# A two-layer hybrid block on eight cores: prologue order, 4 KB broadcast runs, and GpSimd's work behind XN

## Chip, cores and metric

One Trainium2 chip, eight cores, all running the same program; two cores share a batch element, compute its first layer twice over, and from the linear attention on each works on its own 128 tokens. No core talks to another. The metric is the device time of the slowest core in microseconds.

## The reference

For each of 4 batch elements x is 256 tokens by 256 features. Eight blocks are added to x one after the other, each fed with a layer norm of x.

```python
x = x + mamba(ln(x))       # 48 heads of 64, state 128, causal conv of 4 taps, silu, scan, rms norm, gate
x = x + experts(ln(x))     # 16 routed experts (top 4) and 4 shared ones, silu(x w1) * (x w3) @ w2
x = x + shift_scan(ln(x))  # token shift, gate, second norm, decayed scan over 64 states
x = x + experts(ln(x))     # the same weights again
x = x + linear_attn(ln(x)) # 16 heads with exponential decay
x = x + small_experts(ln(x))   # 8 experts, top 2
x = x + dilated_attn(ln(x))    # segments of 64, every second token
x = x + small_experts(ln(x))
# ln(x) = (x - mean) / sqrt(var + 1e-5), without weights
```

In the first block the scan is done in chunks of 128 tokens: with cum the running sum of dt * A of a head, y = ((C B^T) * exp(cum_t - cum_s) masked to s <= t) x, plus what comes from the state before.

## The kernel before

Tokens lie on partitions in two tiles of 128. All semaphores and the order of each engine's instructions are written by hand; SyncE issues all DMAs, on one queue, in program order.

**The prologue** loads x and the first weights, norms x (VectorE statistics, GpSimd's power for the reciprocal root, VectorE's XN), transposes XN on TensorE, evicts it on ScalarE into XT (`xt_out(0)`, scaled by COL), projects B, C and dt, and computes dt (tiles dtr, dta), dA and the running sums. ScalarE's program begins with eA = exp(A_log), from ROW, and then `xt_out(0)`. GpSimd splits XT into a high and a low float32r part (XH, XL), then the gate weights WZ (WZH, WZL), then subtracts for WXL. ScalarE copies the transposed sums to CUMT; SyncE stores them to the DRAM tensor `cum_rows`, waits, and reads them back broadcast to all 128 partitions.

**The mixer** runs 12 steps, n = 2g + c: six groups g of eight heads, two token tiles c. `load_decays(n)` brings RB (in the trace RBE), 8 heads x 128 sums for every partition, 512 KB. GpSimd in step n does the gate of step n - 1 (two multiplies, Y and G), in even steps `to_end` (XS), then `skip` (XD), in even steps `left_of_state` (H1), then `mask(n + 2)`, which adds the causal mask to RB, and in odd steps WZL. ScalarE takes the exponentials of the masked sums (`decay`), the high parts WXH and WZH, the tanh of conv and gate. VectorE multiplies M, does the conv taps of the next group, the two silus (L895), GTR, WXL, Y0, Y1, SZ and H1. SyncE's loop, for n from 2:

```python
for n in range(2, STEPS + 1):
    load_decays(n)     # waits for decay(n - 2); RB(2) waits for the fourth silu
    load_conv(g + 1) if c == 0 else load_heads(g + 1)   # WX / WZ and H0
    ...                # WO, and two experts of WU2, WD2
```

Nine transfers for later layers (KL, SM, WG, BD, W3, WO3, T3, GATE, SLOPE, 942 KB) stand between `load_decays(1)` and this loop; they are first read at the mixer's end (L477 on).

**The expert layers** take 20 experts; ScalarE makes the high parts UH and DH of each expert's weights, GpSimd the low parts UL (`weights_low`, L511) and DL (`down_low`, L517), TensorE three float32r matmuls for each product. Three experts are ahead in the ring.

**Norms between the layers**: `norm_scales(layer)` on GpSimd waits for VectorE's statistics and gives rstd; VectorE's L865 makes XN, two tiles; TensorE transposes them. GpSimd goes on at once: after layer 1's rstd with UL(1), UL(2), DL(0); after layer 2's with four masked decays (L522, for the linear attention) and the clearing of V5; after layer 4's with the clearing of EB7. In layer 2 VectorE goes on from XN with KEEP (L1095).

Of the kernel before, what the change touches and what calls it, by code (L numbers as in the profile page):

```python
# [14 lines left out]
FP32 = mybir.dt.float32  # L15
# [35 lines left out]
LH = 16  # L51
# [8 lines left out]
RING, DRING = 3, 4  # L60
# [21 lines left out]
def program(nc, x, consts, last_consts, rows, cols, wx, wz, wbcdt, wout, chan, state, inw, h0, small, w3, wo3, t3,  # L82
            wu2, wd2, wu6, bu6, wd6, wg6, bd6, w5, wo5, out):
    ctx = ExitStack()
    with ctx:
# [174 lines left out]
        av_in_psum = sem("av_in_psum")  # L260


        cum_rows = nc.dram_tensor("cum_rows", (NH, T), FP32, kind="Internal").ap()

        def heads(ap):
            return ap.rearrange("p (h d) -> p h d", h=GH)
# [40 lines left out]
        @block.sync  # L307
        def _(sp):
            def load_conv(g):
                if g >= 2:  # L310
                    sp.wait_ge(up_in_psum, GC * (g - 1))
                sp.dma_start(WX[:, g % 2, :, :], wx[g]).then_inc(wx_loaded[g % 2], 16)

            def load_heads(g):
                if g >= 2:
                    sp.wait_ge(wzl_ready, g - 1)
                sp.dma_start(WZ[:, g % 2, :, :], wz[g]).then_inc(wz_loaded[g % 2], 16)
                if g >= 2:
                    sp.wait_ge(h1_begun, g - 1)
                    sp.wait_ge(i_in_psum, NT * (g - 2) + 1)  # L320
                sp.dma_start(H0[:, g % 2, :], h0[g]).then_inc(h0_loaded[g % 2], 16)

            def load_out(g):
                if g >= 2:
                    sp.wait_ge(o_in_psum, NT * (g - 1))
                sp.dma_start(WO[:, g % 2, :, :], wout[g]).then_inc(wo_loaded[g % 2], 16)

            def load_decays(n):
                g, c = divmod(n, NT)
                if n == 2:  # L330
                    sp.wait_ge(xc_ready, GC)
                if n >= 3:
                    sp.wait_ge(decay_ready, n - 1)
                sp.dma_start(RB[:, n % 2, :, :], cum_rows[g * GH:g * GH + GH, c * P:c * P + P].partition_broadcast(P)
                             ).then_inc(rb_loaded[n % 2], 16)

            sp.dma_start(X[:, :, :], x.rearrange("(t p) d -> p t d", p=P)).then_inc(x_loaded, 16)
            sp.dma_start(K[:, :], consts).then_inc(consts_loaded, 16)
            sp.dma_start(WB[:, :, :], wbcdt).then_inc(wb_loaded, 16)
            sp.dma_start(COL[:, :, :], cols).then_inc(cols_loaded, 16)  # L340
            sp.dma_start(ROW[:, :], rows[0:3 * NH].partition_broadcast(P)).then_inc(rows_loaded, 16)
            load_conv(0)
            sp.dma_start(CH[:, :, :], chan).then_inc(chan_loaded, 16)
            sp.dma_start(STATE[:, :, :], state).then_inc(chan_loaded, 16)
            sp.dma_start(NW[:, :], inw).then_inc(chan_loaded, 16)
            load_heads(0)
            load_conv(1)
            load_out(0)
            load_heads(1)
            load_out(1)  # L350
            sp.wait_ge(cumt_ready, 1)
            sp.dma_start(cum_rows, CUMT[:, :]).then_inc(cumt_stored, 16)
            sp.wait_ge(cumt_stored, 16)
            load_decays(1)
            sp.dma_start(KL[:, :], last_consts).then_inc(small_loaded, 16)
            sp.dma_start(SM[:, :, :], small).then_inc(small_loaded, 16)
            sp.dma_start(WG[:, :], wg6).then_inc(small_loaded, 16)
            sp.dma_start(BD[:, :], bd6).then_inc(small_loaded, 16)
            sp.dma_start(W3[:, :, :], w3).then_inc(small_loaded, 16)
            sp.dma_start(WO3[:, :], wo3).then_inc(small_loaded, 16)  # L360
            sp.dma_start(T3[:, :], t3).then_inc(small_loaded, 16)
            sp.dma_start(GATE[:, 0, :], rows[3 * NH:3 * NH + D].partition_broadcast(P)).then_inc(small_loaded, 16)
            sp.dma_start(SLOPE[:, :], rows[3 * NH + D:3 * NH + D + LH].partition_broadcast(P)).then_inc(small_loaded, 16)

            for n in range(2, STEPS + 1):
                g, c = divmod(n, NT)
                if n < STEPS:
                    load_decays(n)
                if c == 0 and g + 1 < NG:
                    load_conv(g + 1)  # L370
                if c == 1 and g + 1 < NG:
                    load_heads(g + 1)
                if c == 0 and g >= 3:
                    load_out(g - 1)
                if n < STEPS:
                    q = n - 2
                    two = slice(2 * q, 2 * q + 2)
                    sp.dma_start(WU2[:, two, :], wu2[:, two, :]).then_inc(w2_loaded[q // 2], 16)
                    sp.dma_start(WD2[:, two, :], wd2[:, two, :]).then_inc(w2_loaded[q // 2], 16)
            sp.dma_start(BU6[:, :], bu6).then_inc(last_loaded, 16)  # L380
            sp.wait_ge(layer_done, 1)
            sp.dma_start(W5, w5).then_inc(last_loaded, 16)
            sp.dma_start(WO5, wo5).then_inc(last_loaded, 16)
            sp.dma_start(WU6, wu6).then_inc(last_loaded, 16)
            sp.dma_start(WD6, wd6).then_inc(last_loaded, 16)

            sp.wait_ge(layer_done, 8)
            own = out.rearrange("(r a) d -> a r d", a=2)
            for par in range(2):
                sp.dma_start(own[par], XO[64 * par:64 * par + 64, :]).then_inc(out_stored, 16)  # L390
            sp.wait_ge(out_stored, 2 * 16)

        @block.gpsimd
        def _(pool):
# [21 lines left out]
            chain.link(pool.tensor_copy(XH[:, :, :], XT[:, :, :]))  # L416
            pool.tensor_tensor(XL[:, :, :], XT[:, :, :], XH[:, :, :].bitcast(FP32), op=ALU.subtract)

            pool.wait_ge(wz_loaded[0], 16)
            chain.link(pool.tensor_copy(WZH[:, :, :], WZ[:, 0, :, :]))  # L420
            pool.tensor_tensor(WZL[:, :, :], WZ[:, 0, :, :], WZH[:, :, :].bitcast(FP32), op=ALU.subtract).then_inc(wzl_ready, 1)
# [58 lines left out]
                chain.link(pool.tensor_scalar(DMASK[:, :], dist, 0.0, None, ALU.is_ge))  # L480

            pool.wait_ge(rows_loaded, 16)
            mask(1)
            for n in range(STEPS):
                if 0 < n <= POOL_GATES:
                    gate(n - 1)
                if n % NT == 0:
                    to_end(n // NT)
                skip(n)
                if n % NT == 0:  # L490
                    left_of_state(n // NT)
                if n + 2 < STEPS - 1:
                    mask(n + 2)
                if n % NT == NT - 1 and n + 1 < STEPS:

                    g = (n + 1) // NT
                    pool.wait_ge(wzh_ready, g)
                    pool.tensor_tensor(WZL[:, :, :], WZ[:, g % 2, :, :], WZH[:, :, :].bitcast(FP32), op=ALU.subtract).then_inc(wzl_ready, 1)
                if n + 2 == STEPS - 1:
                    mask(n + 2)  # L500
                if n == STEPS - 2:
                    distances()
# [16 lines left out]
            def decays_masked(h):  # L519
# [2 lines left out]
                pool.tensor_tensor(DEC[:, h:h + 4, :], DEC[:, h:h + 4, :], DMASK[:, :].unsqueeze(1).to_broadcast([P, 4, P]),  # L522
                                   op=ALU.mult).then_inc(dec_ready, 1)

            weights_low(0)
            norm_scales(1).then_inc(rstd_ready, 1)
            for n in range(1, RING):
                weights_low(n)
            down_low(0)
            for s in range(2 * N2):  # L530
                if s + RING < 2 * N2:
                    weights_low(s + RING)
                if s + 1 < 2 * N2:
                    down_low(s + 1)
                if s == N2 - 1:

                    pool.wait_ge(gate_tanh, 2)
                    chain.link(pool.tensor_scalar(GATE[:, 0, :], GATE[:, 0, :], 0.5, 0.5, ALU.mult, ALU.add))
                    pool.tensor_scalar(T3[:, 1:2], T3[:, 1:2], -0.5, None, ALU.mult).then_inc(time_ready, 1)
                    pool.tensor_scalar(GATE[:, 1, :], GATE[:, 0, :], -1.0, 1.0, ALU.mult, ALU.add).then_inc(time_ready, 1)  # L540
                    norm_scales(2).then_inc(rstd_ready, 1)
                    for h in range(0, LH, 4):
                        decays_masked(h)
                    pool.memset(V5, 0.0).then_inc(v_cleared, 1)
                    for layer in (3, 4):
# [16 lines left out]
        def _(act):  # L562
# [67 lines left out]


            act.preload_act_table_set("natural_log_exp_and_others")
            act.wait_ge(rows_loaded, 16)
            act.activation(eA[:, :], ROW[:, NH:2 * NH], ACT.Exp).then_inc(ea_ready, 1)
            act.wait_ge(cols_loaded, 16)
            xt_out(0, scale=lambda k: COL[:, 0, k:k + 1])

            act.wait_ge(abs_ready, 1)
            act.activation(dta[:, :, :], dta[:, :, :], ACT.Exp, scale=-1.0).then_inc(act_self, 1)
# [1060 lines left out]
```

## Time and profile before

| | us |
|---|---|
| two runs, median | 335.83 (335.25 and 336.41) |
| profiled execution | 335.48 |
| its span, core 1 (slowest) | 333.7 |
| spans of cores 0 and 2 to 7 | 330.2, 329.3, 332.3, 331.5, 330.7, 330.1, 332.2 |
| granted clock of the cores | 0.973 to 0.985 |
| PE, DVE, ACT, POOL busy | 301.6, 245.7, 172.0, 205.5 |

The profiled execution lies 1.8 us above the longest span. TensorE's busy time holds many matmuls that only keep it occupied (L1221). All rows are of core 1.

### The profile page before, as it was taken

Reading aid. Unit: us, or ns where it says so; the run is one execution under the profiler, and the core shown is the slowest. Engines: PE = TensorE matmul, PEld = TensorE weight load, DVE = VectorE, ACT = ScalarE, POOL = GpSimd, SP = SyncE. Lnnn points to the kernel's source line nnn. Section 1 sums busy time; section 2 is a strip of 40 time slices with the busy share of each in tenths; the row PEclk is TensorE's granted clock in tenths of the full one; section 3 lists DMA queues with packets and bytes.
Section 4 is the critical chain, followed back from the end, with each engine's and each line's share of the span. In section 5 each row is a group of like instructions: output and inputs, shape, how many; then the busy total and the mean of one; then the engine's idle time right before and its main releaser. Section 6 shows DMA issues by size and latency. Waiting matters only on the chain.

```text
span 333.7 us, 5706 instructions; the slowest of 8 cores (329.3 to 333.7 us)
## 1 busy us (share of the span) xinstructions
PE 301.6 (90%) x1900; PEld 239.2 (72%) x1900; DVE 245.7 (74%) x541; ACT 172.0 (52%) x483; POOL 205.5 (62%) x188
## 2 busy tenths in 40 slices
PE   6688669989898997989999997999999999999995
PEld 2586547868776785747999974449999966666574
DVE  3486659999999998945999976357999855346444
ACT  1386368876768684225798840217677512020220
POOL 3526299999999999155799988127999611000000
PEclk9999969999999999999999997999999999999999
DMA  5957994887677450019000000000000000000000
GB/s 118 323 150 141 282 245 176 245 256 248 183 258 227 170 178 0 0 53 352 9 0 3 0 3 0 1 2 0 2 1 3 0 2 0 2 0 0 2 1 16
DMA packets 20941, 30.46 MB, mean 91 GB/s; under 512 B 2232, under 2 KB 14384, under 8 KB 20528
## 3 DMA queue, kind: packets, MB, share of 16 engines
q1 hardware_dynamic: 20912, 30.10, 29.4%
q8 instruction: 15, 0.25, 0.3%
q14 instruction: 14, 0.11, 0.1%
HBM read 29.91 MB, written 0.18 MB: 90 GB/s over the span
## 4 chain that ended last, share of the span: by engine, by line
PE 46%; DVE 12%; issue 2%; POOL 2%; ACT 1%; POOLq 0%; DVEq 0%; ACTq 0%
PE BANKS L1221 6%; PE BANKS L1409 5%; PE BANKS L1410 5%; PE BANKS L1411 5%; PE BANKS L1236 3%; PE BANKS L1430 3%; PE BANKS L1431 2%; PE BANKS L1432 2%; PE BANKS L1565 2%; PE BANKS L1338 2%; DVE XN L865 2%; DVE bn L855 1%; PE BANKS L1587 1%; POOL rstd L401 1%; PE BANKS L1582 1%
## 5 line engine op out<-in xcount | busy, mean ns | idle before, releaser
L511 POOL TENSOR_TENSOR UL<-WU,UH 128x512 fp32r<-128x512 f32 x40 | 51.8, 1296 | 14.1 <-ACT UH L722 11.7
L1221 PE MATMUL BANKS<-zerob 128*128 128x512 bf16 x178 | 44.8, 395 | 1.2 <-DVE zerob L870 1.2
L1409 PE MATMUL BANKS<-XH,UH 128*128 128x256 f32 x160 | 45.3, 283 | 0.0
L1410 PE MATMUL BANKS<-XL,UH 128*128 128x256 f32 x160 | 44.9, 280 | 0.0
L1411 PE MATMUL BANKS<-XH,UL 128*128 128x256 f32 x160 | 44.8, 280 | 0.0
L471 POOL TENSOR_TENSOR RBE<-RBE,CMASK 128x1024 f32<-128x1024 f32 x11 | 27.1, 2464 | 10.1 <-DMA RBE<-cum_rows 10.1
L1221 PEld LDWEIGHTS BANKS<-zerob 128*128 128x128 bf16 x178 | 17.6, 102 | 20.9 <-issue 4.1
L517 POOL TENSOR_TENSOR DL<-WD,DH 128x256 fp32r<-128x256 f32 x40 | 29.9, 749 | 1.4 <-ACT DH L727 1.4
L1409 PEld LDWEIGHTS BANKS<-XH,UH 128*128 128x128 f32 x160 | 30.1, 188 | 0.7 <-DVE XL L1032 0.7
L611 ACT ACTIVATE RBE<-RBE,ncum 128x128 f32<-128x128 f32 x88 | 27.9, 389 | 5.1 <-POOL RBE L471 5.1
L1411 PEld LDWEIGHTS BANKS<-XH,UL 128*128 128x128 f32 x160 | 30.3, 189 | 0.0
L1059 DVE SCALAR_TENSOR_TENSOR X<-BANKS,CW,X 128x256 f32<-128x256 f32 x68 | 29.5, 474 | 0.9 <-PE BANKS L1434 0.9
L400 POOL TENSOR_SCALAR rstd<-mv 128x2 f32<-128x2 f32 (+1 forms) x9 | 2.2, 243 | 45.3 <-DVE mv L858 45.2
L1410 PEld LDWEIGHTS BANKS<-XL,UH 128*128 128x128 f32 x160 | 30.1, 188 | 0.0
L888 DVE SCALAR_TENSOR_TENSOR CV<-BANKS,CH,CV 128x256 f32<-128x256 f32 x60 | 24.4, 471 | 1.3 <-ACT BANKS L582 1.3
L1357 PEld LDWEIGHTS BANKS<-XTOK,M 128*128 128x128 f32 x192 | 23.1, 191 | 1.8 <-DVE M L957 1.0
L722 ACT CAST UH<-WU 128x512 fp32r<-128x512 f32 x40 | 24.4, 615 | 0.0
L1039 DVE SCALAR_TENSOR_TENSOR XD<-XD,BANKS 128x256 f32<-128x256 f32 x40 | 16.7, 418 | 8.6 <-ACT XD L744 5.8
L1357 PE MATMUL BANKS<-XTOK,M 128*128 128x64 f32 x192 | 22.9, 272 | 0.1
L1338 PE MATMUL BANKS<-WO,GTR 128*128 128x256 f32 x96 | 23.0, 383 | 0.0
L1430 PE MATMUL BANKS<-DH,FH 128*128 128x256 f32 x76 | 21.9, 289 | 1.2 <-DVE FL L1050 1.2
L1431 PE MATMUL BANKS<-DL,FH 128*128 128x256 f32 x76 | 21.5, 283 | 0.0
(283 smaller groups left out, 794.8 us busy)
## 6 DMA issues: line engine op xcount, KB each, us to landing
RBE<-cum_rows SPq DMA_DIRECT2D x11, 512.0 KB, 6.4
WU<-in_wu SPq DMA_DIRECT2D x10, 512.0 KB, 7.3
WX<-in_wx SPq DMA_DIRECT2D x6, 512.0 KB, 7.8
WZ<-in_wz SPq DMA_DIRECT2D x6, 512.0 KB, 7.4
WO<-in_wout SPq DMA_DIRECT2D x6, 512.0 KB, 8.3
WD<-in_wd SPq DMA_DIRECT2D x10, 256.0 KB, 8.0
H<-in_h SPq DMA_DIRECT2D x6, 256.0 KB, 6.8
WX<-in_w SPq DMA_DIRECT2D x1, 1024.0 KB, 6.9
```

The lines of the kernel that those rows point to most:

```text
L511: pool.tensor_tensor(UL[:, n % RING, :], WU2[:, n % N2, :], UH[:, n % RING, :].bitcast(FP32), op=ALU.subtract).then_inc(ul_ready, 1)
L517: pool.tensor_tensor(DL[:, n % DRING, :], WD2[:, n % N2, :], DH[:, n % DRING, :].bitcast(FP32), op=ALU.subtract).then_inc(dl_ready, 1)
L611: ins = act.activation(E[:, c, h, :], sums, ACT.Exp, bias=ncum[:, c, g * GH + h:g * GH + h + 1])
L1059: ins = dve.scalar_tensor_tensor(X[:, t, :], PS[4 + d % 4][:, t * D:t * D + D], CW[:, e, t:t + 1], X[:, t, :], ALU.mult, ALU.add)
L1221: pe.matmul(bank, zerob[:, 0:P], zerob[:, :], start=True, stop=True)
L1338: ins = pe.matmul(PS[7][:, c * D:c * D + D], GTR[:, c, k * P:k * P + P], WO[:, g % 2, k, :], start=False, stop=n == STEPS - 1 and k == GC ...
L1357: ins = pe.matmul(PS[2][:, of_head], M[:, c, h, :], XTOK[:, g % 2, c, of_head], start=True, stop=True)
L1409: pe.matmul(to, high, XH[:, k, :], start=k == 0, stop=False)
L1410: pe.matmul(to, high, XL[:, k, :], start=False, stop=False)
L1411: ins = pe.matmul(to, low, XH[:, k, :], start=False, stop=k == KD - 1)
L1430: pe.matmul(to, FH[:, s % 3, tokens], DH[:, s % DRING, :], start=first, stop=False, skip_group_check=True)
L1431: pe.matmul(to, FH[:, s % 3, tokens], DL[:, s % DRING, :], start=False, stop=False, skip_group_check=True)
```

## The change

The sums are stored chunk by chunk, so that the eight heads of a step are one run of 4 KB. The nine late transfers move to step 4 of SyncE's loop, behind its WD2. ScalarE evicts XT before it computes eA. GpSimd waits for dA (`da_ready`) before it splits WZ, and does `left_of_state(0)` ahead of `mask(1)`. Between the layers GpSimd waits for the finished XN (`normalised`) before it goes on, UL(1) goes ahead of layer 1's norm, two of the four masked decays go behind layer 3's, and V5 and EB7 behind layer 4's.

```diff
-        cum_rows = nc.dram_tensor("cum_rows", (NH, T), FP32, kind="Internal").ap()
+        cum_rows = nc.dram_tensor("cum_rows", (NT, NH, P), FP32, kind="Internal").ap()
...
-                sp.dma_start(RB[:, n % 2, :, :], cum_rows[g * GH:g * GH + GH, c * P:c * P + P].partition_broadcast(P)
+                sp.dma_start(RB[:, n % 2, :, :], cum_rows[c, g * GH:g * GH + GH, :].partition_broadcast(P)
...
-            sp.dma_start(cum_rows, CUMT[:, :]).then_inc(cumt_stored, 16)
+            sp.dma_start(cum_rows.rearrange("c h t -> h c t"), CUMT[:, :].rearrange("h (c t) -> h c t", c=NT)).then_inc(cumt_stored, 16)
             sp.wait_ge(cumt_stored, 16)
             load_decays(1)
-            sp.dma_start(KL[:, :], last_consts).then_inc(small_loaded, 16)
...
-            sp.dma_start(SLOPE[:, :], rows[3 * NH + D:3 * NH + D + LH].partition_broadcast(P)).then_inc(small_loaded, 16)
...
+                if n == 4:
+                    sp.dma_start(KL[:, :], last_consts).then_inc(small_loaded, 16)
...
+                    sp.dma_start(SLOPE[:, :], rows[3 * NH + D:3 * NH + D + LH].partition_broadcast(P)).then_inc(small_loaded, 16)
...
+            pool.wait_ge(da_ready, 1)
             pool.wait_ge(wz_loaded[0], 16)
             chain.link(pool.tensor_copy(WZH[:, :, :], WZ[:, 0, :, :]))
...
             pool.wait_ge(rows_loaded, 16)
+            left_of_state(0)
             mask(1)
...
-                if n % NT == 0:
+                if n and n % NT == 0:
                     left_of_state(n // NT)
...
+            def normalised(layer):
+                pool.wait_ge(xn_ready, NT * (layer + 1))
+
             weights_low(0)
+            weights_low(1)
             norm_scales(1).then_inc(rstd_ready, 1)
-            for n in range(1, RING):
-                weights_low(n)
+            normalised(1)
+            weights_low(2)
             down_low(0)
...
                     norm_scales(2).then_inc(rstd_ready, 1)
-                    for h in range(0, LH, 4):
-                        decays_masked(h)
+                    normalised(2)
+                    decays_masked(0)
+                    decays_masked(4)
+                    norm_scales(3).then_inc(rstd_ready, 1)
+                    normalised(3)
+                    decays_masked(8)
+                    decays_masked(12)
+                    norm_scales(4).then_inc(rstd_ready, 1)
+                    normalised(4)
                     pool.memset(V5, 0.0).then_inc(v_cleared, 1)
-                    for layer in (3, 4):
-                        norm_scales(layer).then_inc(rstd_ready, 1)
                     pool.memset(EB7, 0.0).then_inc(v_cleared, 1)
...
+            act.wait_ge(cols_loaded, 16)
+            xt_out(0, scale=lambda k: COL[:, 0, k:k + 1])
             act.wait_ge(rows_loaded, 16)
             act.activation(eA[:, :], ROW[:, NH:2 * NH], ACT.Exp).then_inc(ea_ready, 1)
-            act.wait_ge(cols_loaded, 16)
-            xt_out(0, scale=lambda k: COL[:, 0, k:k + 1])
```

## Rows read from the trace of the kernel before

**Rows 1.** Busy time by stage: stretch, length, then PE, PEld, DVE, ACT, POOL, clock, DMA share, GB/s.
```profile
39.68:125.00 85.32, 75.47 (x442) 61.58 (x443) 78.86 (x123) 62.71 (x180) 84.10 (x50) 0.96 0.70 221
```
**Rows 2.** Waits between 20 and 46 us: total, times, longest.
```profile
POOL RBE L471 <- DMA RBE<-cum_rows: 10.1, 2, 6.3
...
ACT WXH L629 <- DMA WX<-in_wx: 4.8, 1, 4.8
```
**Rows 3.** GpSimd's instructions in order of time: start, duration, idle before.
```profile
28.03 2.35 POOL L471 TENSOR_TENSOR RBE<-RBE,CMASK 128x1024 f32<-128x1024 f32 x1 [3.83 <-DMA RBE<-cum_rows]
...
32.35 1.04 POOL L451 TENSOR_TENSOR H<-H,eend 128x512 f32<-128x512 f32 x1
39.68 2.34 POOL L471 TENSOR_TENSOR RBE<-RBE,CMASK 128x1024 f32<-128x1024 f32 x1 [6.29 <-DMA RBE<-cum_rows]
...
64.81 2.38 POOL L471 TENSOR_TENSOR RBE<-RBE,CMASK 128x1024 f32<-128x1024 f32 x1
```
**Rows 4.** SyncE's DMA issues in order of time.
```profile
19.24 0.34 SPq L352 DMA_DIRECT2D cum_rows<-CUMT  x1
20.83 0.38 SPq L334 DMA_DIRECT2D RBE<-cum_rows  x1
21.26 0.58 SPq L355 DMA_DIRECT2D KL<-in_last_consts  x1
...
27.45 0.43 SPq L334 DMA_DIRECT2D RBE<-cum_rows  x1
...
55.54 0.38 SPq L334 DMA_DIRECT2D RBE<-cum_rows  x1
```
**Rows 5.** The line that loads RB (L334), from issue to landing.
```profile
DMA to landing us min/median/max: 5.5/6.4/12.2
```
**Rows 6.** VectorE in order of time: XN in layers 1 to 4.
```profile
148.65 2.61 DVE L865 TENSOR_SCALAR XN<-X,mv,rstd 128x256 f32<-128x256 f32 x2 [1.16 <-POOL rstd L401]
...
201.18 2.61 DVE L865 TENSOR_SCALAR XN<-X,mv,rstd 128x256 f32<-128x256 f32 x2 [1.13 <-POOL rstd L401]
...
211.56 0.74 DVE L865 TENSOR_SCALAR XN<-M,mv,rstd 128x256 f32<-128x256 f32 x2 [1.15 <-POOL rstd L401]
...
221.32 1.32 DVE L865 TENSOR_SCALAR XN<-X,mv,rstd 128x256 f32<-128x256 f32 x2 [1.13 <-POOL rstd L401]
```
**Rows 7.** GpSimd in order of time, behind the rstd of layers 1 and 2.
```profile
148.58 2.53 POOL L511 TENSOR_TENSOR UL<-WU,UH 128x512 fp32r<-128x512 f32 x2
...
201.12 5.47 POOL L522 TENSOR_TENSOR RBE<-RBE,DMASK 128x512 f32<-128x512 f32 x4
```
**Rows 8.** The prologue in order of time, all engines.
```profile
6.81 1.08 PE L1227 MATMUL BANKS<-K,XN 128*128 128x128 f32 x4 [1.19 <-DVE XN L865]
...
9.12 0.24 ACT L634 ACTIVATE eA<-ROW 128x48 f32<-128x48 f32 x1 [7.12 <-DMA ROW<-in_rows]
...
13.75 1.03 DVE L910 SCALAR_TENSOR_TENSOR dta<-dtr 128x96 f32<-128x96 f32 x1
...
15.45 1.76 DVE L912 SCALAR_TENSOR_TENSOR dtr<-dtr,dta 128x96 f32<-128x96 f32 x1 [0.67 <-ACT dta L641]
...
17.24 0.26 DVE L914 SCALAR_TENSOR_TENSOR dA<-dtr,eA 128x96 f32<-128x96 f32 x1
```
**Rows 9.** Stretches of two and of half a microsecond; the last two columns are DMA.
```profile
18.00:20.00 2.00, 2.00 (x13) 1.72 (x12) 1.85 (x5) 1.16 (x6) 0.00 (x0) 1.00 0.64 259
...
32.00:32.50 0.50, 0.50 (x2) 0.00 (x0) 0.22 (x1) 0.50 (x3) 0.50 (x2) 1.00 1.11 64
58.50:59.00 0.50, 0.50 (x5) 0.45 (x4) 0.50 (x2) 0.00 (x0) 0.50 (x1) 1.00 0.80 198
...
62.00:62.50 0.50, 0.50 (x7) 0.50 (x6) 0.50 (x3) 0.50 (x3) 0.45 (x1) 1.00 1.00 406
```
**Rows 10.** VectorE in order of time, step 1 of the mixer.
```profile
43.93 0.76 DVE L895 SCALAR_TENSOR_TENSOR TH<-BANKS,CV 128x256 f32<-128x256 f32 x2 [4.64 <-ACT BANKS L586]
45.86 0.69 DVE L935 TENSOR_TENSOR GTR<-BANKS,NW 128x512 f32<-128x512 f32 x1 [1.17 <-PE BANKS L1330]
```

More of the change, by code:

```diff
@@ L351, in _ @@
             sp.wait_ge(cumt_ready, 1)
-            sp.dma_start(cum_rows, CUMT[:, :]).then_inc(cumt_stored, 16)
+            sp.dma_start(cum_rows.rearrange("c h t -> h c t"), CUMT[:, :].rearrange("h (c t) -> h c t", c=NT)).then_inc(cumt_stored, 16)
             sp.wait_ge(cumt_stored, 16)
             load_decays(1)
-            sp.dma_start(KL[:, :], last_consts).then_inc(small_loaded, 16)
[L356 to L362, printed above, removed]
-            sp.dma_start(SLOPE[:, :], rows[3 * NH + D:3 * NH + D + LH].partition_broadcast(P)).then_inc(small_loaded, 16)
             for n in range(2, STEPS + 1):
@@ L379, in _ @@
                     sp.dma_start(WD2[:, two, :], wd2[:, two, :]).then_inc(w2_loaded[q // 2], 16)
+                if n == 4:
+                    sp.dma_start(KL[:, :], last_consts).then_inc(small_loaded, 16)
+                    sp.dma_start(SM[:, :, :], small).then_inc(small_loaded, 16)
+                    sp.dma_start(WG[:, :], wg6).then_inc(small_loaded, 16)
+                    sp.dma_start(BD[:, :], bd6).then_inc(small_loaded, 16)
+                    sp.dma_start(W3[:, :, :], w3).then_inc(small_loaded, 16)
+                    sp.dma_start(WO3[:, :], wo3).then_inc(small_loaded, 16)
+                    sp.dma_start(T3[:, :], t3).then_inc(small_loaded, 16)
+                    sp.dma_start(GATE[:, 0, :], rows[3 * NH:3 * NH + D].partition_broadcast(P)).then_inc(small_loaded, 16)
+                    sp.dma_start(SLOPE[:, :], rows[3 * NH + D:3 * NH + D + LH].partition_broadcast(P)).then_inc(small_loaded, 16)
             sp.dma_start(BU6[:, :], bu6).then_inc(last_loaded, 16)
```

## The prediction

> **What bounds the kernel now.** I read first the busy time by stage, then who waited for whom between 20 and 46 us, then the instructions of GpSimd, SyncE and VectorE in order of time, all on core 1, the slowest.
>
> From 39.68 to 125 us GpSimd is busy 84.10 of 85.32 us and VectorE 78.86 [rows 1]. These are the steps of the mixer, and both engines run them back to back: whatever comes earlier at the head of this stretch comes out earlier at its end. So the question for the first half of the change is when the stretch begins. Ahead of it stand two waits, both for the broadcast of cumulated sums (tile RB, printed as RBE): 10.1 us in two waits, the longest 6.3, and ScalarE waits 4.8 us for the weights WX that follow it in the queue [rows 2]. The reader should see in the GpSimd rows that mask(1) starts at 28.03 after 3.83 us of nothing, and mask(2) at 39.68 after 6.29 us of nothing, although the last instruction before it was left_of_state at 32.35 [rows 3].
>
> Why RB(2) is so late is in SyncE's rows: RB(1) is issued at 20.83, then come the nine late constants, first KL at 21.26, and only at 27.45 is RB(2) issued [rows 4]. It lands 12.2 us later, the longest of eleven; the shortest, the last one, takes 5.5 [rows 5].
>
> The second half of the change is about the norms. XN takes 2.61 us for its two tiles behind the mixer and again behind the first expert layer, 1.32 behind the scan layer, but 0.74 in layer 3 [rows 6]. The slow ones have GpSimd's tensor_tensors beside them: UL from 148.58 and the masked decays from 201.12, each starting as the rstd is finished [rows 7]. In layer 3 GpSimd had nothing to do. Same instruction, same shape: the difference is what GpSimd does meanwhile. XN is on the chain there, for TensorE transposes it next.
>
> **The change, part by part.**
>
> *Prologue order.* ScalarE's first work, eA, waits 7.12 us for ROW and starts at 9.12, and the eviction of XT stands behind it in program order, though the transposes were over at 7.89 (6.81 + 1.08) [rows 8]. COL, which XT needs, is issued ahead of ROW. Turning the two round gives 1.2 us. GpSimd's work on WZ moves behind dA. The two VectorE instructions that overlap it, dta and dtr, take 1.03 and 1.76 us where dA, of the same shape, takes 0.26 [rows 8]: 0.77 + 1.50 = 2.27 us. Together about 3.5 us for everything that hangs on dA, so dA comes near 13.7 instead of 17.24; I keep 3.1 of it, because TensorE has its first projections to finish in between. WZL itself (128x1024 like a mask, 2.35 us [rows 3]) then ends near 17. Its reader, the first z projection, stands in TensorE's order behind the sums, B and C, so I cost the new wait at nothing; if that cover were gone it would be up to 2.35. Behind the waiting instruction GpSimd has only WXL, which already waited for ScalarE.
>
> *RB(1).* The store of the sums could be issued 3.1 us earlier than 19.24 [rows 4]. But the queue still moves 259 GB/s on average from 18 to 20 us [rows 9], the weights of the first two groups, and the store is behind them. So I let the read go out at 20.3, half a microsecond before today's 20.83. Then 4 KB runs instead of eight of 512 B. While RB(5) alone is moving, the queue gives 198 GB/s at a DMA share of 0.80; while weights move, 406 at 1.00 [rows 9]. 512 KB at 200 take 2.6 us, at 400 1.3. The price of an RB in an emptied queue is thus between 5.5 (the row, nothing gained) and 4.2 (1.3 less); I take 4.5, nearer to the lower end, since the weights' runs are the nearer in length to 4 KB. RB(1) lands at 24.8 (24.5 to 25.8), and mask(1) starts there instead of at 28.03: **3.2 us**, 2.2 to 3.5 by these ends. If the store is not held back at all, GpSimd could start 2.5 us sooner still, of which VectorE's chain in step 0 could use what the prologue gives beyond 3.2, an estimated 1 us at most. left_of_state(0), 1.04 us, now lies in the wait ahead of mask(1), where GpSimd is idle.
>
> The Trainium skill, "DMA: Bandwidth & Descriptors", section Specifications, puts the smallest transfer for line rate at 512 B. By that the old runs are already as good as the new, and an RB would stay at 5.5; it is a rival below. The row with 198 GB/s speaks against it here.
>
> *The nine constants.* With them gone, RB(2) follows RB(1) at once. It is issued as soon as the fourth silu is done, about 22.3, and has until mask(1), XS and XD are through: 24.8 + 2.35 + 2 x 1.04 (XS and XD have H1's shape) = 29.2. Seven microseconds are enough by [rows 5] unless something is in front. WX behind it has until about 33. So the wait of 6.29 goes. What is late next? VectorE: its own chain of step 1 must still run, and it cannot start earlier than the 3.2 us allow. What is empty on it there is 4.64 us ahead of the silu at 43.93 (ScalarE was held by WX and then mask(2)) and 1.17 us ahead of GTR at 45.86 (TensorE held by G) [rows 10]. These **5.8 us** close up; the rest of GpSimd's 10 us turns into slack against VectorE. Sum for the mixer 9.0 us.
>
> *Where the nine go.* They are issued in step 4, behind WD2. Nobody needs them until the mixer's end. But RB(5) is now behind them. Today it is issued at 55.54 and its mask starts at 64.81 [rows 3, 4]: 9.3 us to land in. The nine held RB(2) by 12.2 - 5.5 = 6.7 us [rows 5], and I take that as their queue time. Ahead of them in step 4 go RB(4), WX, WU and WD, 1.8 MB, 4.5 us at 400 GB/s behind a start of some 1.5; so they end an estimated 12.7 us after RB(4)'s issue. RB(5) is issued one step, about 9.5 us, after RB(4), waits 3.2 and then lands, 6 to 8 us after its issue. Cost nothing, but it is close; 12.2 - 9.3 = 2.9 us if it is as late as RB(2) was.
>
> *The norms.* 2.61 to 0.74 twice, 1.32 to 0.74 once: 1.87 + 1.87 + 0.58 = **4.3 us** [rows 6]. GpSimd's work behind XN: UL(1) now precedes the norm, and fits between UL(0) and the statistics; UL(2) and DL(0) end about 2 us after XN, before the third expert asks for them. Of the masked decays two run behind layer 2's XN and two behind layer 3's, into a stretch where GpSimd is idle; V5 and EB7 go behind layer 4's. If GpSimd's tensor_tensors now slow KEEP, the multiply that follows XN in layer 2, TensorE's projection covers it. Bounds of this term: 2.2 (half of it comes back as later UL and DL) to 4.3.
>
> **Sum.** 3.2 + 5.8 + 4.3 = 13.3 us. The profiled execution took 335.48 us (span 333.7 and 1.8 around it), 0.35 below the median of 335.83. 335.48 - 13.3 = 322.2; from the median 322.5, which I take. Other cores wait less for RB(2), so the slowest core of the new kernel may have gained a little less; this is in the range.
>
> **The rivals.**
>
> *Longer runs give nothing.* RB(1) lands at 20.3 + 5.5 = 25.8, the mixer loses 1.0 of its 9.0, and the time is 323.5. For it: the rows do not separate run length from eight pieces per partition. Against: half the rate at 512 B. This is the outcome by the rule of the Trainium skill quoted above.
>
> *The stall moves to step 4.* The nine stand in front of RB(5) as they did in front of RB(2); mask(5) waits 2.9 us, and as both engines are full the mixer ends that much later: 325.4. For: 12.2 us to landing today, with the very same nine in front. Against: 9.3 us of slack and a quicker RB.
>
> *The waits for XN do not pay* (the change doesn't do what it says): XN is slow for another reason, or UL comes late by what XN wins. 335.83 - 9.0 = 326.8. Against: 0.74 in layer 3.
>
> *Slower than before: a single 4 KB row read by 128 partitions.* From 32 to 32.5 us the queue moves 64 GB/s at a share of 1.11 [rows 9], with broadcasts of short rows in flight. If the new RB went at that rate it would take 8.2 us, and with some 1.5 MB of weights per step at 400 GB/s (3.8 us) a step's transfers need 12.0 us against some 9.6 of work: 2.4 us in each of ten steps, 24 us, and 322.5 + 24 = 346. It decides from the point where an RB takes over 5.8 us, 90 GB/s. Against: all partitions read the same 4 KB today, in pieces, at 198.
>
> **How the numbers follow.** Forecast 0.57 (319 to 325), longer runs give nothing 0.13, the stall moves 0.18, the norms don't pay 0.07, slower 0.05. The low end takes an RB(1) at 4.2 (0.3), an unheld store (1.0) and one or two collisions between VectorE and GpSimd, like the 1.50 on dtr, that no longer happen in the first steps (2.2): 319.0. The high end takes the moved stall with 2.1 us of the norms lost, 327.5, and an RB(1) at 5.5, 328.5. Two per cent, about what a measurement can tell from no change, is 6.7 us or 329.1. Faster by more than that holds in the first four cases, except where two of them meet and step 1 also gives less than 5.8: 0.87. Within 2%: 0.08. Slower: 0.05, the last rival.
>
> **What would show it.** Right: mask(1) near 24.8 and mask(2) near 29 with no wait for DMA; the silu of step 1 near 36.6; no drop of the granted clock in step 1, since TensorE no longer idles there; XN at 0.74 us for two tiles in layers 1, 2 and 4; RB(5) landing before GpSimd asks. Wrong: a wait for DMA ahead of mask(5); mask(2) still late with the nine gone; XN short, but the first expert's matmul no earlier after the statistics. The prediction fails most easily in the two landings that I had to estimate, RB(1)'s and RB(5)'s.

## The result, and the profile after

The changed kernel takes 326.1 us (median; 324.2 to 328.1) where the kernel before took 337.0 beside it. The ratio is 0.967, 95% interval 0.964 to 0.971: 3.3% or 11 us faster, where 4.0% or 13.3 us were forecast. Executions in which one die ran at a lower clock throughout are left out of all medians and ratios. The profiled execution took 325.21 us; core 0 is the slowest with a span of 323.4, the others have 318.2 to 322.9. In the kernel before it was core 1, so the two traces are compared slowest to slowest: 333.7 - 323.4 = 10.3 us.

GpSimd of core 0, in order of time (start, duration, idle before), beside [rows 3]:
```profile
25.66 2.35 POOL L472 TENSOR_TENSOR RBE<-RBE,CMASK 128x1024 f32<-128x1024 f32 x1 [2.46 <-DMA RBE<-cum_rows]
...
30.87 2.41 POOL L472 TENSOR_TENSOR RBE<-RBE,CMASK 128x1024 f32<-128x1024 f32 x1 [0.84 <-DMA RBE<-cum_rows]
...
56.77 1.05 POOL L433 TENSOR_TENSOR XD<-XTOK,ROW 128x512 f32<-128x512 f32 x1
59.38 2.40 POOL L472 TENSOR_TENSOR RBE<-RBE,CMASK 128x1024 f32<-128x1024 f32 x1 [1.56 <-DMA RBE<-cum_rows]
61.75 3.33 POOL L500 TENSOR_TENSOR WZL<-WZ,WZH 128x1024 fp32r<-128x1024 f32 x1
```
mask(1) starts 2.37 us earlier than before, mask(2) 8.81 us earlier and with 0.84 us of wait instead of 6.29. But mask(5) now waits 1.56 us for RB(5), one of the signs by which the prediction wanted to be called wrong. SyncE's issues, beside [rows 4], show why:
```profile
17.24 0.33 SPq L352 DMA_DIRECT2D cum_rows<-CUMT  x1
22.00 1.73 SPq L334 DMA_DIRECT2D RBE<-cum_rows  x2
...
39.31 0.33 SPq L334 DMA_DIRECT2D RBE<-cum_rows  x1
...
42.32 0.70 SPq L371 DMA_DIRECT2D KL<-in_last_consts  x1
...
48.14 0.52 SPq L379 DMA_DIRECT2D SLOPE<-in_rows  x1
48.70 0.65 SPq L334 DMA_DIRECT2D RBE<-cum_rows  x1
```
The store goes out 2 us earlier, yet the read of RB(1) goes out 1.2 us later than before: the store itself takes 4.76 us behind the weights. RB(1) then lands in 3.66 us. RB(5) is issued behind the nine and lands 10.6 us later.

VectorE, beside [rows 6, 8, 10]:
```profile
12.87 0.26 DVE L925 SCALAR_TENSOR_TENSOR dA<-dtr,eA 128x96 f32<-128x96 f32 x1
...
38.02 0.81 DVE L906 SCALAR_TENSOR_TENSOR TH<-BANKS,CV 128x256 f32<-128x256 f32 x2
...
70.65 0.69 DVE L946 TENSOR_TENSOR GTR<-BANKS,NW 128x512 f32<-128x512 f32 x1 [4.55 <-PE BANKS L1341]
...
144.02 0.73 DVE L876 TENSOR_SCALAR XN<-X,mv,rstd 128x256 f32<-128x256 f32 x2 [1.16 <-POOL rstd L401]
...
194.69 0.73 DVE L876 TENSOR_SCALAR XN<-X,mv,rstd 128x256 f32<-128x256 f32 x2 [1.13 <-POOL rstd L401]
195.46 0.69 DVE L1106 TENSOR_TENSOR M<-XN,GATE 128x512 f32<-128x512 f32 x1
...
201.92 0.74 DVE L876 TENSOR_SCALAR XN<-M,mv,rstd 128x256 f32<-128x256 f32 x2 [1.15 <-POOL rstd L401]
...
211.67 0.74 DVE L876 TENSOR_SCALAR XN<-X,mv,rstd 128x256 f32<-128x256 f32 x2 [1.13 <-POOL rstd L401]
```
The silu of step 1 is at 38.02 instead of 43.93, with nothing empty ahead of it. XN takes 0.73 or 0.74 us everywhere. New is the 4.55 us ahead of GTR at 70.65. TensorE on the same core shows how 1.56 us of a late mask became that much:
```profile
65.22 0.47 PE L1322 MATMUL BANKS<-WZH,XH 128*128 128x512 f32 x1 [3.23 <-POOL WZL L500]
...
66.28 0.63 PE L1322 MATMUL BANKS<-WZH,XH 128*128 128x512 f32 x1
...
67.56 2.61 PE L1368 MATMUL BANKS<-XTOK,M 128*128 128x64 f32 x16
70.01 0.61 PE L1341 MATMUL BANKS<-K,G 128*128 128x128 f32 x4
...
85.51 0.40 PE L1322 MATMUL BANKS<-WZH,XH 128*128 128x512 f32 x1
...
86.21 1.89 PE L1368 MATMUL BANKS<-XTOK,M 128*128 128x64 f32 x16
```
and by stretch of two microseconds (PE, PEld, DVE, ACT, POOL busy, clock, DMA share, GB/s):
```profile
62.00:64.00 2.00, 0.00 (x0) 0.00 (x0) 2.00 (x5) 1.98 (x7) 2.00 (x1) 1.00 0.99 369
...
66.00:68.00 2.00, 2.00 (x8) 1.61 (x7) 0.10 (x1) 0.75 (x3) 1.87 (x3) 0.50 0.85 279
```
WZL stands behind the late mask on GpSimd and takes 3.33 us (2.83 to 2.85 in the same step on cores 2 to 7), so TensorE is empty 3.23 us ahead of the z projection, where it is 0.57 on cores 2 and 4. Then its granted clock is 0.50 (1.2 GHz) instead of 1.00: a z matmul takes 0.63 us where it takes 0.40 one pair of steps later, the products with M 2.61 instead of 1.89. From the first z matmul to the end of the transposes it is 5.40 us instead of 4.2, and VectorE waits for all of it. Core 1 has the same slip one pair earlier (mask(3) 1.65 us late, VectorE empty 4.51); the other six cores have none.

Slowest to slowest, layer 1's XN starts at 148.65 before and 144.02 after: the mixer gained **4.6 us**. From that XN on, the gains are 1.86 (to layer 2's XN), 3.15 (to layer 3's), 0.01 and 0.60, together with the rest **5.7 us**.

### The profile page after: what moved, and what is told of

The parts are those of the page before. It is cut to its first block, busy times and chain, and to the rows that moved or that the text cites. A ratio compares the mean times of both kernels' runs of the same rounds, so it can differ in the third digit from the quotient of the medians.

```text
span 323.4 us, 5710 instructions; the slowest of 8 cores (318.2 to 323.4 us)
## 1 busy us (share of the span) xinstructions
PE 300.9 (93%) x1900; PEld 238.9 (74%) x1900; DVE 237.7 (73%) x541; ACT 172.1 (53%) x483; POOL 205.4 (63%) x188
## 4 chain that ended last, share of the span: by engine, by line
PE 47%; DVE 12%; POOL 2%; issue 2%; ACT 1%; POOLq 0%; DVEq 0%; ACTq 0%
PE BANKS L1232 6%; PE BANKS L1420 5%; PE BANKS L1421 5%; PE BANKS L1422 5%; PE BANKS L1441 3%; PE BANKS L1442 3%; PE BANKS L1443 3%; PE BANKS L1576 2%; PE BANKS L1247 2%; PE BANKS L1349 2%; DVE bn L866 1%; PE BANKS L1598 1%; POOL rstd L401 1%; PE BANKS L1593 1%; PE BANKS L1516 1%
## 5 line engine op out<-in xcount | busy, mean ns | idle before, releaser
L1232 PE MATMUL BANKS<-zerob 128*128 128x512 bf16 x178 | 43.8, 389 | 1.2 <-DVE zerob L881 1.2
L1368 PEld LDWEIGHTS BANKS<-XTOK,M 128*128 128x128 f32 x192 | 23.9, 197 | 3.4 <-DVE M L968 2.5
L1368 PE MATMUL BANKS<-XTOK,M 128*128 128x64 f32 x192 | 23.8, 278 | 1.2 <-DVE M L968 1.1
```

Source lines behind the costliest of these rows:

```text
L1232: pe.matmul(bank, zerob[:, 0:P], zerob[:, :], start=True, stop=True)
L1368: ins = pe.matmul(PS[2][:, of_head], M[:, c, h, :], XTOK[:, g % 2, c, of_head], start=True, stop=True)
```

## The experiments

In this table "second silu" is the conv silu of step 1 on the latest core; "XN" the latest start of layer 1's XN; "stalls" the number of cores on which VectorE is empty for over 2 us at one place between 35 and 80 us. Times are medians. Kernels of one letter ran on one chip beside the kernel before, which took 337.0, 336.5, 337.1, 336.3 and 336.8 us (letters R, A to D).

| kernel | | us | ratio to before | second silu | XN | stalls |
|---|---|---|---|---|---|---|
| before | R | 337.0 | 1 | 43.9 | 148.7 | 7 |
| the whole change | R | 326.1 | 0.967 (0.964 to 0.971) | 39.4 | 144.0 | 2 |
| norms_only | A | 330.4 | 0.980 (0.976 to 0.984) | 45.1 | 149.9 | 5 |
| mixer_only | A | 331.3 | 0.983 (0.978 to 0.988) | 40.1 | 144.8 | 3 |
| nine_back | A | 329.8 | 0.978 (0.974 to 0.983) | 41.8 | 149.1 | 7 |
| runs_512 | A | 329.5 | 0.977 (0.970 to 0.983) | 41.6 | 149.4 | 5 |
| nine_last | B | 325.6 | 0.967 (0.960 to 0.973) | 40.9 | 144.7 | 0 |
| nine_last_wo_late | B | 325.1 | 0.966 (0.960 to 0.972) | 37.5 | 143.6 | 4 |
| order_back | B | 329.0 | 0.976 (0.967 to 0.985) | 41.3 | 147.8 | 5 |
| before_warm (one run) | B | 335.2 | | 43.6 | 149.9 | 8 |
| whole_again | C | 327.2 | 0.973 (0.968 to 0.978) | 39.7 | 145.4 | 3 |
| by_need | C | 328.9 | 0.977 (0.965 to 0.989) | 37.9 | 147.9 | 6 |
| by_need_experts | C | 324.0 | 0.964 (0.955 to 0.972) | 36.8 | 143.1 | 2 |
| gap_filled | D | 322.3 | 0.959 (0.956 to 0.962) | 37.9 | 141.0 | 0 |

**The two halves.** norms_only is the kernel before with the changed order of GpSimd between the layers; mixer_only is the changed kernel without it.

> The kernel before with the norm part alone: GpSimd waits for XN, UL(1) ahead of layer 1's norm, masked decays, V5 and EB7 spread. Theory A (GpSimd's tensor_tensors slow XN, and in layer 2 the late XN also lets TensorE idle so that its granted clock falls to 0.52-0.63): XN 0.74 us in layers 1, 2 and 4, clock 1.00 in layer 2's shift projection, XN of layer 2 to XN of layer 3 about 7.2 us instead of 10.38; the mixer ends where it ended (slowest core near 145.5); gain 5.6 us, ratio 0.983. Rival B (UL(2) and DL(0) come late by what XN wins, as the prediction's third rival had it): XN short, but ratio 0.990 or more. Rival C (the 3.15 us between layers 2 and 3 come from something other than the norm part): XN 0.74, but that interval stays near 8.5 and the gain is 4.3 us, ratio 0.987.

> The changed kernel with the norms as before: prologue order, 4 KB runs, the nine in step 4. Theory A (the two halves do not touch each other): XN again 2.61, 2.61 and 1.32 us; the slowest core's mixer ends at 140 to 141 with the same wait for RB(5); gain about 5 us, ratio 0.985 (0.983 to 0.988). Rival B (the halves overlap, each hides part of the other): gain of this one and of the norms alone add to over 13 us or under 9 us, where both together gave 11.

XN was 0.73 to 0.74 on all eight cores of the first and 2.61, 2.61 and 1.32 in the second. 336.5 - 330.4 = 6.1 us and 336.5 - 331.3 = 5.2 us make 11.3, the whole gave 11: within the 1.5 us or so by which each of these times is uncertain, the halves do not touch each other. In norms_only the interval from layer 2's XN to layer 3's is 7.2 us on every core, so the 3.15 us belong to the norm part.

**Where the 1.3 us beyond the forecast come from.** In [rows 6] that interval is 10.38 us on core 1. On cores 2 and 3 of the same execution it is 8.84, and there layer 1 is 1.3 to 1.5 us longer instead. On core 1 TensorE had stood empty for 1.17 us ahead of the first transpose of layer 2 and for 0.83 us ahead of the second, and then the kernel before shows:
```profile
202.00:204.00 2.00, 0.59 (x3) 0.35 (x4) 1.97 (x3) 0.37 (x1) 2.00 (x3) 1.00 0.00 0
204.00:206.00 2.00, 2.00 (x8) 1.39 (x8) 1.47 (x1) 0.37 (x1) 2.00 (x2) 0.63 0.00 0
206.00:208.00 2.00, 2.00 (x7) 1.60 (x6) 0.85 (x2) 0.00 (x0) 1.05 (x2) 0.52 0.00 0
```
The run before_warm fills just these gaps, with four more matmuls ahead of the transposes and three between the two tiles:

```diff
-            def transpose_xn(layer, whole=True, warm=0):
+            def transpose_xn(layer, whole=True, warm=0, between=0):
...
+                    if t == 0:
+                        keep_warm(PS[3], between)
...
-            keep_warm(PS[3], 16)
-
-            transpose_xn(2, warm=3)
+            keep_warm(PS[3], 20)
+
+            transpose_xn(2, warm=3, between=3)
```

> The kernel before with four more matmuls that keep TensorE occupied ahead of layer 2's transposes and three between its two tiles; nothing else. Theory A (of the 3.15 us won between layers 2 and 3 some 1.5 are the granted clock, which fell to 0.52 to 0.63 on six of eight cores of the kernel before after TensorE had idled 1.17 and 0.83 us there, and earlier, in layer 1, on the other two): XN still 2.61 us, clock 1.00 in layer 2's shift projection, XN of layer 2 to XN of layer 3 about 8.85 us instead of 10.38 on those cores. Rival B (it is KEEP's 1.64 us against 0.69, the rest of GpSimd's interference): the interval stays above 10 us.

Its core 0, VectorE and then the stretches:
```profile
200.85 2.63 DVE L865 TENSOR_SCALAR XN<-X,mv,rstd 128x256 f32<-128x256 f32 x2 [1.14 <-POOL rstd L401]
203.51 1.64 DVE L1095 TENSOR_TENSOR M<-XN,GATE 128x512 f32<-128x512 f32 x1
...
209.70 0.74 DVE L865 TENSOR_SCALAR XN<-M,mv,rstd 128x256 f32<-128x256 f32 x2 [1.15 <-POOL rstd L401]
```
```profile
202.00:204.00 2.00, 1.55 (x8) 0.83 (x9) 1.97 (x3) 0.37 (x1) 2.00 (x3) 1.00 0.00 0
204.00:206.00 2.00, 2.00 (x10) 1.51 (x9) 1.55 (x2) 0.37 (x1) 2.00 (x2) 1.00 0.00 0
```
XN and KEEP are as slow as before, the clock is 1.00, and the interval is 8.83 to 8.85 us on all eight cores. So 1.5 us of the 3.15 were the clock, and the remaining 1.6 the shorter XN and KEEP. (On core 1 layer 1 came out 1.4 us longer, as on cores 2 and 3 before; the 335.2 us of a single run say nothing about the total.)

**The parts of the mixer half, one undone at a time.** nine_back puts the nine transfers back between RB(1) and the loop; runs_512 stores the sums as (NH, T) again; order_back undoes the edits of ScalarE's and GpSimd's prologue.

> The changed kernel with the nine late transfers back between RB(1) and RB(2). Theory A (the nine held RB(2), and moved to step 4 they hold RB(5)): RB(1) lands as in the changed kernel, mask(1) 24 to 26; RB(2) lands 10 to 12 us after its issue and mask(2) starts at 36 to 39 with a wait for DMA; the silu of step 1 comes 3 to 5 us later than at 38.0, and no core waits for RB(5); the slowest mixer end at 141 to 145, ratio to the kernel before 0.970 to 0.980. Rival B (the place of the nine is worth nothing, the 4 KB runs and the order do it all): mask(2) at 31, silu of step 1 at 38, ratio 0.967 as the whole change. Rival C (the stall moved to step 4 costs as much as the one removed): the wait for RB(2) is back, but core 0's mixer ends no later than 140.9, ratio 0.967.

Theory A in its mechanism: no core waits for RB(5), and the ratio lies in its range. The second silu is 2.4 us later than with the whole change on the latest core (3 to 5 were expected), the last core reaches layer 1's XN 5.1 us later, one core also stalls behind a mask(3) that is 1.9 us late, and mask(2) waits 4.0 to 6.5 us on all cores, as in the kernel before. Core 7:
```profile
26.60 2.35 POOL L472 TENSOR_TENSOR RBE<-RBE,CMASK 128x1024 f32<-128x1024 f32 x1 [3.83 <-DMA RBE<-cum_rows]
37.51 2.34 POOL L472 TENSOR_TENSOR RBE<-RBE,CMASK 128x1024 f32<-128x1024 f32 x1 [6.54 <-DMA RBE<-cum_rows]
```
Without the move, order and runs together buy only 330.4 - 329.8 = 0.6 us over norms_only, less than the uncertainty of either: an earlier mask(1) is followed by a longer wait for RB(2).

> The changed kernel with the sums stored head by head again, so that RB is read in runs of 512 B. Theory A (run length sets the rate): RB(1) takes about 5.5 us from issue to landing instead of 3.7, mask(1) 1.5 to 2 us later than at 25.7 on core 0, RB(5) later still behind the nine; ratio 0.970 to 0.975. Rival B (longer runs give nothing, as the prediction's first rival had it): the shortest landing stays at 3.5 us and the ratio at 0.967. Rival C (the new store with its rows taken apart is slower than the old one, which eats part of what the runs give): the old store lands at least 0.5 us sooner after its issue than the new one.

Theory A. From its issue to mask(1), RB(1) takes 4.4 to 7.4 us over the cores, median 6.1, as in the kernel before (4.8 to 7.2, 6.2); with 4 KB runs 3.5 to 6.1, median 4.0 (4.9 in whole_again). The new store costs nothing that the rows show: to RB(1)'s issue it takes 3.4 to 6.0 us, the old one 2.9 to 6.0. And behind the nine RB(5) comes later still, so that five cores stall where it was two, or three in whole_again. The time is 3.4 us longer than the whole change's 326.1 and 2.3 longer than whole_again's 327.2, but the intervals of the ratios overlap: that the landing is shorter is shown, what it is worth in the whole is not settled. Core 0, GpSimd and then VectorE:
```profile
63.51 3.44 POOL L472 TENSOR_TENSOR RBE<-RBE,CMASK 128x1024 f32<-128x1024 f32 x1 [2.73 <-DMA RBE<-cum_rows]
```
```profile
74.82 0.69 DVE L946 TENSOR_TENSOR GTR<-BANKS,NW 128x512 f32<-128x512 f32 x1 [5.20 <-PE BANKS L1341]
```
The rule of the Trainium skill that the prediction weighed ("DMA: Bandwidth & Descriptors", Specifications: line rate from 512 B) does not hold for this broadcast read: the same 512 KB landed in the median 1.2 to 2.1 us later in runs of 512 B than in runs of 4 KB, and the measurement decides. Whether the shorter run or the eightfold number of pieces does it, no run separates.

> The changed kernel with the prologue's order as before: eA ahead of XT on ScalarE, WZ split beside dta and dtr, left_of_state(0) behind step 0's skip. Theory A (the earlier dA ends in a longer wait for the store, since RB(1) is issued at 19.7 to 22.0 in the changed kernel and at 19.5 to 21.5 in the one before): dA at 13 to 17 again, RB(1) issued at 20 to 22 all the same, ratio 0.966 to 0.971, within the uncertainty of the whole change. Rival B (the prediction: 3.1 us of the order reach the mixer): dA 3 us later, mask(1) 2 to 3 us later, ratio 0.975.

RB(1) is issued at 19.7 to 21.8, as theory A had it, and mask(1) is no later than with the whole change; but the time is 2 to 3 us longer, more than A allowed. dA is at 14.7 to 17.7, behind dA VectorE nowhere waits over 0.94 us ahead of the first silu, so its own chain is what is late there, and four cores wait 1.8 to 2.0 us for RB(3). The intervals of the two ratios overlap, so what the order is worth stays open between nothing and 3 us. What is shown is that it does not come through RB(1).

**The stall that moved.** nine_last issues the nine in step 11.

```diff
-                if n == 4:
+                if n == STEPS - 1:
```

> The changed kernel with the nine late transfers in the last step but one of SyncE's loop (step 11) instead of step 4. Theory A (the nine hold RB(5), and a mask that is 0.7 to 2.7 us late empties VectorE for 2.7 to 6.2 us): no core waits for RB(5) and no core has an idle stretch of VectorE over 2 us between 60 and 80 us; the slowest core is now one whose mask(1) is late, its mixer ends at 140 to 141; ratio to the kernel before 0.958 to 0.965, under the 0.967 of the whole change. Rival B (RB(5) is late because of the expert weights and RB(4) in front of it, not the nine): the wait stays, ratio 0.967. Rival C (the nine are then late for the mixer's end): a wait for DMA near 135 us, ratio 0.970 or more.

No core waits for RB(5) any more, so the nine were what held it; rivals B and C fall. No other stall is left either, but the slip on core 1 of the whole change stood behind RB(3), which is issued ahead of the nine, so that its absence here is not their doing. Yet the time is hardly shorter, 325.6 (0.967 as the whole change had it, 0.973 in whole_again; the intervals overlap), and A's 0.958 to 0.965 was missed. In this trace the slowest core is one that never stalled. Core 6, SyncE and then GpSimd:
```profile
16.56 0.33 SPq L352 DMA_DIRECT2D cum_rows<-CUMT  x1
21.72 1.33 SPq L334 DMA_DIRECT2D RBE<-cum_rows  x2
```
```profile
28.08 2.34 POOL L472 TENSOR_TENSOR RBE<-RBE,CMASK 128x1024 f32<-128x1024 f32 x1 [5.57 <-DMA RBE<-cum_rows]
```
The store of 48 KB took 5.16 us and RB(1) 6.36. A late mask(1) on some cores and a late RB(5) on others seem to cost nearly the same, and the slowest core of eight feels whichever is left. In the whole change core 6 (first kind) was only 0.5 us ahead of core 0 (second kind).

**The store set free.** Both runs keep the nine in step 11. nine_last_wo_late also issues both WO behind RB(1); by_need issues them in steps 2 and 4.

> The same, and the two transfers of WO go from ahead of the sums' store to behind RB(1). Theory A (the store is held by the weights ahead of it; from its issue to the issue of RB(1) 3.4 to 6.5 us pass where about 2 are needed, as on the cores of the kernel before whose store is issued at 19): RB(1) is issued about 2 us behind the store, at 17.5 to 19, mask(1) at 21 to 23 on all cores, the first silu at 28 or earlier, where VectorE's own chain of step 0 becomes what is late; the slowest mixer end at 137 to 139; ratio 0.950 to 0.957. Rival B (the store waits for the queue's start-up, not for weights): RB(1) issued as before at 20 to 22, ratio as for the nine in step 11 alone. Rival C (the wait comes back as WX or RB(2) late behind WO): mask(2) or the first conv waits for DMA, ratio not under 0.960.

> The nine in step 11, and WO(0) and WO(1) issued where the later groups have theirs, in steps 2 and 4 behind WX, instead of ahead of the sums' store. Theory A (up to step 4 the queue is the bound: from 24 to 52 us its share is 0.8 to 1.05, so whatever is put ahead of an RB makes that RB late): RB(1) issued at 17.3 to 19, mask(1) at 22 to 24, mask(2) with less wait than the 0.6 to 2.7 us it had with both WO ahead of it; the queue's share stays near 1.0 to 50 us and a mask of step 1 to 3 still waits for DMA on some cores; ratio to the kernel before 0.955 to 0.965. Rival B (with the two WO out of the way nothing waits any more): no wait for DMA over 0.5 us behind mask(2), ratio 0.950 to 0.955.

RB(1) is issued 1.6 to 3.0 us behind the store, and the second silu of the latest core comes 3.0 to 3.4 us earlier than with nine_last. But the time is 325.1, and with by_need even 328.9, no better than the whole change. Rival C was right for the first: mask(2) waits 0.6 to 2.7 us, mask(3) again up to 2.4, and four cores stall. In by_need the mechanism was A's (a mask behind step 1 waits), its 0.955 to 0.965 was missed: RB(3), now behind WX, WO and the expert weights, is up to 4.8 us late and six cores stall. Core 0, GpSimd and TensorE, then the clock:
```profile
41.71 2.66 POOL L470 TENSOR_TENSOR RBE<-RBE,CMASK 128x1024 f32<-128x1024 f32 x1 [4.77 <-DMA RBE<-cum_rows]
...
46.81 0.77 PE L1320 MATMUL BANKS<-WZH,XH 128*128 128x512 f32 x1 [4.71 <-POOL WZL L498]
```
```profile
50.00:52.00 2.00, 2.00 (x12) 2.00 (x11) 0.00 (x0) 0.95 (x3) 2.00 (x3) 0.50 0.86 288
```
VectorE then stands empty 6.88 us. The Trainium skill ("DMA: Bandwidth & Descriptors", Queues, rings and completion order) says that each DMA engine takes descriptors in ring order; the rows fit that: with little ahead of it an RB lands in 4 us, with the nine or with these weights ahead of it in 11.

**What nobody needs yet, out of the way.** by_need_experts is by_need with the expert weights started in step 4 instead of 2 (768 KB a step by the profile; the expectation's 1 MB was too much). gap_filled has that too, and moves WO(0) into the wait for the store (the first line here; the others are in both):

```diff
+            load_out(0)
             sp.wait_ge(cumt_stored, 16)
             load_decays(1)
...
-                if n < STEPS:
-                    q = n - 2
+                for q in {4: (0,), 5: (1,), 6: (2,), 7: (3,), 8: (4, 5), 9: (6, 7), 10: (8, 9)}.get(n, ()):
```

> The same, and the expert weights, 1 MB a step from step 2 on, begin in step 4 and catch up in steps 8 to 10. Theory A (the queue is the bound up to step 4, and the 2 MB of expert weights that nobody needs before the first expert layer are what is too much in it): the share falls under 0.8 between 30 and 45 us, masks 2 to 5 wait for no DMA, the first silu at 28, the second at 35 to 36 on all cores, VectorE nowhere empty for over 2 us; mixer ends at 136 to 138.5 on all cores; ratio 0.948 to 0.956. Rival B (what is late in the first steps is VectorE's and ScalarE's own chain): masks in time, but the second silu stays at 36 to 38 and the ratio at 0.960 to 0.966. Rival C (the expert weights come late for layer 1): a wait for DMA in the first expert layer.

> The changed kernel unaltered, on the same chip as the two above. Every theory expects its 0.967 of the kernel before (0.964 to 0.971), 326 us, with the slowest core set either by a wait for RB(5) or RB(3) or by a late RB(1).

> As the nine in step 11, the expert weights from step 4 on and WO(1) in step 4, but WO(0) is issued right behind the sums' store, where the queue's share is 0.16 to 0.21 while SyncE waits for the store to land, instead of ahead of RB(3). Theory A (RB(3) is late by what stands in front of it, and a mask(3) that is 1.7 us late lets TensorE idle 2.8 us ahead of the z projection, whereupon its clock falls to 0.5 and VectorE stands empty 4.5 us): RB(1) is issued and lands up to 1.5 us later, which VectorE's chain of step 0 covers (first silu still at 27.3 to 28.5); RB(3) lands about 1.5 us earlier, mask(3) waits under 0.5 us on all cores, no core's clock falls between 36 and 60 us and none has VectorE empty over 2 us; all mixer ends at 137.5 to 139; ratio to the kernel before 0.952 to 0.960, 1 to 2 us under the 324.0 of the kernel with WO(0) in step 2. Rival B (what counts is the sum of bytes, not whose turn it is): mask(1) or mask(2) waits by what mask(3) no longer does, same time as that kernel. Rival C (WO(0) holds RB(1) beyond what step 0 covers): first silu at 29 or later, over 325 us.

by_need_experts gains 4.9 us over by_need and 3.2 over the whole change on the same chip, in part as A said: mask(3) still waits 0.2 to 1.8 us and two cores stall, so its 0.948 to 0.956 was missed. gap_filled takes that away and is the fastest, 322.3 us; the first silu (27.3 to 29.9) is up to 1.4 us later than theory A expected, and the mixer ends up to 3 us earlier than its 137.5 to 139 (134.2 to 137.9); the waits, the clock and the ratio came as it said. Its slowest core, 4, GpSimd and two stretches:
```profile
24.57 3.40 POOL L470 TENSOR_TENSOR RBE<-RBE,CMASK 128x1024 f32<-128x1024 f32 x1 [0.61 <-DMA RBE<-cum_rows]
...
29.96 2.38 POOL L470 TENSOR_TENSOR RBE<-RBE,CMASK 128x1024 f32<-128x1024 f32 x1
...
36.78 2.36 POOL L470 TENSOR_TENSOR RBE<-RBE,CMASK 128x1024 f32<-128x1024 f32 x1
...
40.00:44.00 4.00, 3.89 (x26) 3.41 (x24) 4.00 (x7) 3.55 (x13) 4.00 (x2) 1.00 0.83 161
```
No core waits over 0.6 us for an RB behind mask(2), the clock is 1.00 on all cores from 30 to 70 us, and VectorE is nowhere empty for over 1 us from 24 to 130 us.

## Why the prediction came out as it did

The direction and the range were right, 326.1 in 319.0 to 328.5, but the time lies outside the 319 to 325 that the forecast itself had at 0.57, between the rivals "the stall moves to step 4" (325.4, 0.18) and "the waits for XN do not pay" (326.8, 0.07); the traces show the mechanism of the first, while the norms did pay. The sum was 2.3 us too large against 11. That it was no further off is in part luck: the mixer gave 4.6 us of the 9.0 forecast, the norms 5.7 for 4.3.

- *RB(1), forecast 3.2 us.* mask(1) came 2.37 us earlier. dA was even better than forecast (12.87 for 13.7), and RB(1)'s landing too (3.66 for 4.5). What failed is "I let the read go out at 20.3": it went out at 22.00, because the store takes 4.8 us behind the weights on this core (1.6 with nothing in front). The early prologue ended in a longer wait.
- *Step 1, forecast 5.8 us, 9.0 for the mixer.* The mechanism was right: without the nine, RB(2) is in time to 0.84 us and VectorE runs through. The second silu gained 5.9 of the 7.3 us that 36.6 stands for. But 4.6 us were left at the mixer's end.
- *The step that failed: the new place of the nine, costed at nothing.* From the second silu to layer 1's XN, core 1 before took 104.7 us, and after the change the two cores that stall both took 106.0, the six others 102.6 to 105.4, and those of gap_filled, without stalls, 102.6 to 103.9. Against the middle of these the moved stall costs an estimated 2 to 3 us on the slowest core; as the cores without it differ by nearly that much, it is not known more closely. The estimate took 400 GB/s for what is in the queue. While the nine and RB(5) move, core 0 shows:
```profile
44.00:48.00 4.00, 3.81 (x27) 3.40 (x28) 3.94 (x9) 3.17 (x10) 3.86 (x3) 1.00 0.96 271
48.00:52.00 4.00, 4.00 (x19) 2.79 (x18) 3.92 (x7) 2.21 (x7) 4.00 (x4) 1.00 0.89 266
52.00:56.00 4.00, 4.00 (x31) 3.73 (x30) 4.00 (x7) 3.21 (x10) 3.87 (x3) 1.00 0.59 89
```
  so RB(5) needed 10.6 us where 6 to 8 were forecast and about 9.1 were there. The rival "the stall moves to step 4" had the mechanism; it priced 2.9 us of a late mask at 2.9, and did not see that a mask 1.6 us late can empty VectorE for 4.55, as TensorE's clock falls behind it.
- Yet to remove this stall alone won nothing sure (nine_last), as the first point, the held store, ends within 0.5 us of it on other cores. With both gone, and the expert weights out of the way, the time is 322.3, about what was forecast for the change itself.
- *Longer runs.* The rival "longer runs give nothing" is refuted for the landing (runs_512). The forecast's 1.0 us was too small for the landing: RB(1) wins 1.2 to 2.1 us in the median. The 198 GB/s that it took for RB(5) alone are the quickest half microsecond of that transfer; from 59 to 61 us the queue moved 144. The medians put the runs at 2 to 3 us with the nine in step 4, where more cores stall without them, but with overlapping intervals.
- *The norms, forecast 4.3 us, measured 5.7 in the traces and 6.1 as a half by itself.* 1.86 and 0.60 are the forecast's 1.87 and 0.58. In layer 2 it is 3.15 for 1.87: the shorter XN also spares TensorE the idle time behind which its clock fell. UL and DL behind XN cost nothing that shows, as layer 1 gave the 1.86. The clock was read for step 1 in the trace of before, but not for layer 2.
- *A single 4 KB row read by all partitions* was no bottleneck: RB(1) landed in 3.5 to 6.1 us, where that rival had 8.2.

## What to carry to other kernels

A transfer moved out of the way of one load stands in the way of the next: count the bytes that the queue must move before each load is due, at the rate that it shows with this mixture (270 GB/s or less here, not the best 400), and move last what is needed last. A stall of an engine that feeds TensorE can cost more than its length where the granted clock falls behind it. With eight cores, the slowest one feels the worst of several causes, so removing one of two nearly equal causes may show nothing.

## What was not expected of the hardware

- The granted clock fell to 0.5 behind TensorE idling 3.23 us (core 0, 62 to 65 us), but also to 0.52 to 0.63 behind two gaps of 1.17 and 0.83 us with little work between them; filling these with seven matmuls shortened that interval by 1.5 us.
- The same RB(1), 4 KB runs and a queue that had run empty, landed in 3.5 to 3.7 us on four cores and in 4.4 to 6.1 on the other four of one execution. No run here tells why.
- 48 KB of sums took 1.6 us from issue to the next issue where little else was in the queue (core 1 before, and six of eight cores of nine_last_wo_late), and 3.4 to 6.0 behind the weights on the eight cores after the change.
